# A two-layer graph block on one core: where the start-up loads are issued, and the height of V's bias matmul

### Which function is being tuned?

```python
h = relu(layernorm(x))
for l in (0, 1):                       # graph layers
    a = softmax(h @ h.T / sqrt(384)) * adj
    attn = a / (a.sum(-1) + 1e-10)
    ctx = (attn * upper) @ (h @ wl[l].T + bl[l]) + diag(attn) * (h @ ws[l].T + bs[l]) \
        + (attn * lower) @ (h @ wr[l].T + br[l])
    h = relu(layernorm(ctx) * ln_w[l] + ln_b[l])
x = x + h
h = relu(layernorm(x))                 # attention, 12 heads of 32
q, k, v = h @ Wq + bq, h @ Wk + bk, h @ Wv + bv
s = q @ k.T / sqrt(32) + beta * adj, where adj > 0, else a very negative number
x = x + softmax(s) @ v
```

### What does the change do?

Biases and normalisation constants of layer 0 are issued by SyncE in step 3, after the first transposing transfer, instead of in step 0. The last three weights (Wq, Wk, Wv) are issued together in step 5 once three splits are done, instead of one each in steps 5, 6 and 7; the attention constants go behind them from step 4. The splits of the weights move between steps 1 and 6 on ScalarE and VectorE. V's bias matmul takes 128 rows, 64 with the high half and 64 with the low one, times 1/64. Four pairs of waits that stand side by side are exchanged.

```diff
--- before.py
+++ after.py
@@ -91,7 +91,7 @@
     kT = [[sb(f"kT_{s}_hi", [128, KT, S], F16), sb(f"kT_{s}_lo", [128, KT, S], F16)] for s in range(2)]
     v_half = [[sb(f"v_{s}_hi", [128, D], F16), sb(f"v_{s}_lo", [128, D], F16)] for s in range(2)]
 
-    bv_part, bv_ones = sb("bv_part", [64, D], F16), sb("bv_ones", [64, 128], F16)
+    bv_part, bv_ones = sb("bv_part", [128, D], F16), sb("bv_ones", [128, 128], F16)
     adj_bias = two("adj_bias", [128, S])
     adj_cut = adj_bias
     scores = two("scores", [128, ROWS, KT, S])
@@ -210,8 +210,6 @@
                     sp.dma_start(x_in[0][i][:, :], rows_of(x, i)).then_inc(x_loaded[0][i], 16)
                 for i in range(2):
                     sp.dma_start(adj_in[0][i][:, :], rows_of(adj, i)).then_inc(adj_loaded[0][i], 16)
-                load_biases(0)
-                load_norm_constants(0)
             if on[11]:
                 if not all(on):
                     sp.wait_ge(y_out_made, n[11])
@@ -221,22 +219,19 @@
                     sp.wait_ge(low_made[0], n[3])
                     sp.wait_ge(proj_done[0][SELF], n[5])
                 transpose_halves(hT[0][p[3]], halves[0][p[3]], hT_landed[0][p[3]])
+            if is_step(t, 3):
+                load_biases(0)
+                load_norm_constants(0)
             if is_step(t, 4):
                 load_weights(sp, 3, 6)
                 for i in range(2):
                     sp.dma_start(adj_in[2][i][:, :], rows_of(adj, i)).then_inc(adj_loaded[2][i], 16)
                 load_biases(1)
                 load_norm_constants(1)
+            if is_step(t, 5):
+                sp.wait_ge(w_lo_made, 3)
+                load_weights(sp, 6, 9)
                 load_attention_constants()
-            if is_step(t, 5):
-                sp.wait_ge(w_lo_made, 1)
-                load_weights(sp, 6, 7)
-            if is_step(t, 6):
-                sp.wait_ge(w_lo_made, 2)
-                load_weights(sp, 7, 8)
-            if is_step(t, 7):
-                sp.wait_ge(w_lo_made, 3)
-                load_weights(sp, 8, 9)
             if on[5]:
                 sp.dma_start(adj_in[1][p[5]][:, :], rows_of(adj, t - 5)).then_inc(adj_loaded[1][p[5]], 16)
             if on[7]:
@@ -386,8 +381,8 @@
                 context(bank[7], deltaT[1][p[5]], proj[1][p[5]], ctx_done[1])
             if on[8]:
                 pe.wait_ge(pT_landed[2][p[8]], loads[8])
+                pe.wait_ge(pT_landed[3][p[8]], loads[8])
                 pe.wait_ge(pT_landed[1][p[8]], loads[8])
-                pe.wait_ge(pT_landed[3][p[8]], loads[8])
                 pe.wait_ge(pT_landed[0][p[8]], loads[8])
                 apply_probs(bank[0], p[8], pv_done)
             if on[2]:
@@ -441,7 +436,7 @@
             nc.scalar.activation(bqk[:, :, :], bqk[:, :, :], ACT.Copy, scale=W_SCALE).then_inc(bqk_scaled, 1)
 
         def split_bv():
-            nc.scalar.activation(bv_part[:, :], bv_rows[0:64, :], ACT.Copy, scale=W_SCALE).then_inc(bv_hi_made, 1)
+            nc.scalar.activation(bv_part[:, :], bv_rows[:, :], ACT.Copy, scale=W_SCALE).then_inc(bv_hi_made, 1)
 
         def high_columns(dst, b, j, made):
             for m in range(KT):
@@ -481,19 +476,20 @@
                 act.wait_ge(h_made[0], n[1])
                 nc.scalar.activation(halves[0][p[1]][:, HI, :], h_rows[0][p[1]][:, :], ACT.Relu).then_inc(high_made[0], 1)
             if is_step(t, 1):
-                split_weights(0, 3)
+                split_weights(0, 1)
+            if is_step(t, 2):
+                split_weights(1, 2)
                 scale_bias3(0)
-            if is_step(t, 3):
+                split_weights(2, 3)
+            if is_step(t, 4):
                 split_weights(3, 6)
                 scale_bias3(1)
-            if is_step(t, 4):
-                split_weights(6, 7)
+            if is_step(t, 5):
+                split_weights(6, 8)
                 scale_bqk()
-                split_bv()
-            if is_step(t, 5):
-                split_weights(7, 8)
             if is_step(t, 6):
                 split_weights(8, 9)
+                split_bv()
             if on[6]:
                 act.wait_ge(x_mid_made, n[6])
                 nc.scalar.activation(sq_junk[2][:, :], x_mid[(t - 6) % 3][:, :], ACT.Square, bias=row_sum[2][p[6]][:, :],
@@ -611,7 +607,7 @@
 
         def split_bv():
             dve.wait_ge(bv_hi_made, 1)
-            nc.vector.scalar_tensor_tensor(bv_part[32:64, :], bv_rows[32:64, :], W_SCALE, bv_part[32:64, :],
+            nc.vector.scalar_tensor_tensor(bv_part[64:128, :], bv_rows[64:128, :], W_SCALE, bv_part[64:128, :],
                                            ALU.mult, ALU.subtract).then_inc(bv_made, 1)
 
         def low_columns(dst, b, j, made):
@@ -837,8 +834,8 @@
                 if not all(on):
                     pool.wait_ge(delta_made[0], n[9])
                 denominator(den[0][p[9]], e_sum[0][p[9]], delta_sum[0][p[9]], den_made[0], den_sq_made[0], n[9])
+                pool.wait_ge(sq_sum_made[0], n[9])
                 pool.wait_ge(den_sq_made[0], n[9])
-                pool.wait_ge(sq_sum_made[0], n[9])
                 nc.gpsimd.tensor_scalar(var_eps[0][p[9]][:, :], sq_sum[0][p[9]][:, :], 1.0 / D ** 3, den[0][p[9]][:, 1:2],
                                         ALU.mult, ALU.add).then_inc(veps_made[0], 1)
                 pool.wait_ge(veps_made[0], n[9])
@@ -851,8 +848,8 @@
                 pool.wait_ge(veps_made[2], n[11])
                 nc.gpsimd.tensor_tensor(rstd[2][p[11]][:, :], var_eps[2][p[11]][:, :], neg_half[:, :],
                                         ALU.pow).then_inc(rstd_made[2], 1)
+                pool.wait_ge(neg_mean_made[2], n[11])
                 pool.wait_ge(rstd_made[2], n[11])
-                pool.wait_ge(neg_mean_made[2], n[11])
                 nc.gpsimd.tensor_scalar(h_rows[1][p[11]][:, :], x_mid[(t - 11) % 3][:, :], neg_mean[2][p[11]][:, :], rstd[2][p[11]][:, :],
                                         ALU.add, ALU.mult).then_inc(h_made[1], 1)
             if on[10]:
@@ -881,7 +878,7 @@
         nc.gpsimd.memset(ident[:, :], 0.0).then_inc(memsets_made, 1)
         nc.gpsimd.memset(tri[:, :, :], 1.0).then_inc(memsets_made, 1)
         nc.gpsimd.memset(neg_half[:, :], -0.5).then_inc(memsets_made, 1)
-        nc.gpsimd.memset(bv_ones[:, :], 1.0 / 32).then_inc(memsets_made, 1)
+        nc.gpsimd.memset(bv_ones[:, :], 1.0 / 64).then_inc(memsets_made, 1)
         pool.wait_ge(memsets_made, 4)
         nc.gpsimd.affine_select(out=ident[:, :], in_=ident[:, :], compare_op=ALU.not_equal, fill=1.0, base=0,
                                 pattern=[[-1, 128]], channel_multiplier=1).then_inc(fills_made, 1)
```

### What did one profiled run look like?

One profiled execution on the slowest core, in us unless ns is written; L12 is line 12 of the kernel. 1 busy time (PEld: TensorE's weight loads), 2 busy tenths in 40 slices (PEclk: granted clock), 3 DMA queues, 4 the chain that ended last, 5 costly groups with the idle time before them and its releaser, 6 DMA issues.

```text
span 1294.6 us, 39770 instructions
## 1 busy us (share of the span) xinstructions
PE 1244.7 (96%) x14144; PEld 846.4 (65%) x14144; DVE 1166.2 (90%) x4490; ACT 955.9 (74%) x3982; POOL 510.9 (39%) x972
## 2 busy tenths in 40 slices
PE   4889999999999999999999999999999999999984
PEld 2466766666676676676666666676666666667662
DVE  4579999999999999999999999999999999999995
ACT  6367777777777777777777777777777777777685
POOL 2353433443443444344343343343343344343230
PEclk9989999999999999999999999999999999999997
DMA  8336556456556546556555556545555655654665
GB/s 243 109 64 112 103 116 123 104 114 121 111 110 122 114 106 126 109 113 120 114 109 122 114 105 121 118 106 117 118 108 115 118 113 112 122 109 98 107 106 98
DMA packets 420022, 148.50 MB, mean 115 GB/s; under 512 B 365808, under 2 KB 419824, under 8 KB 419824
## 3 DMA queue, kind: packets, MB, share of 16 engines
q1 hardware_dynamic: 418624, 144.20, 54.8%
q10 hardware_dynamic: 1200, 1.77, 0.4%
HBM read 45.22 MB, written 12.58 MB: 45 GB/s over the span
## 4 chain that ended last, share of the span: by engine, by line
PE 91%; ACT 3%; SPq 2%; DMA 2%; DVE 1%; issue 0%; POOL 0%; DVEq 0%; POOLq 0%
PE bank L286 42%; PE bank L303 14%; PE bank L295 7%; PE bank L318 6%; PE bank L319 6%; PE bank L312 5%; PE bank L335 3%; PE bank L326 3%; PE bank L342 2%; PE bank L292 1%; ACT probs L453 1%; DMA bias<-in_L_gnn_bs 1%; PE bank L368 1%; PE bank L380 1%; SPq L196 1%
## 5 line engine op out<-in xcount | busy, mean ns | idle before, releaser
L286 PE MATMUL bank<-w_hi,hT 128*128 128x384 f16 x2304 | 618.5, 329 | 0.0
L286 PE MATMUL bank<-w_lo,hT 128*128 128x384 f16 x1152 | 378.2, 328 | 0.0
L286 PEld LDWEIGHTS bank<-w_hi,hT 128*128 128x128 f16 x2304 | 227.0, 99 | 139.5 <-issue 4.0
L453 ACT ACTIVATE probs<-scores,s_nbias 128x128 f32<-128x128 f32 x768 | 295.9, 388 | 0.0
L863 POOL TENSOR_SCALAR adj_bias<-adj_in 128x128 f32<-128x128 f32 x64 | 50.8, 794 | 425.0 <-DVE s_max L625 424.8
L303 PE MATMUL bank<-hT,w_hi 128*128 128x128 f16 x2304 | 199.8, 219 | 0.0
L303 PE MATMUL bank<-hT,w_lo 128*128 128x128 f16 x1152 | 196.3, 219 | 0.0
L303 PEld LDWEIGHTS bank<-hT,w_hi 128*128 128x128 f16 x2304 | 179.7, 98 | 7.8
L625 DVE CUSTOM_DVE_ANT_0 scores<-bank,adj_bias 128x128 f32<-128x128 f32 x768 | 175.6, 283 | 0.8 <-PE bank L326 0.8
L286 PEld LDWEIGHTS bank<-w_lo,hT 128*128 128x128 f16 x1152 | 113.6, 99 | 57.8 <-issue 2.8
L453 ACT ACTIVATION_READ_ACCUMULATOR probs<-scores,s_nbias 128x1 f32 x768 | 144.9, 189 | 0.0
(11 more groups left out here) (124 smaller groups left out, 2973.4 us busy)
## 6 DMA issues: line engine op xcount, KB each, us to landing
x_in<-in_x SPq DMA_DIRECT2D x128, 192.0 KB, 2.6
adj_in<-in_adj SPq DMA_DIRECT2D x192, 64.0 KB, 2.0
out<-w_room SPq DMA_DIRECT2D x64, 192.0 KB, 2.3
probsT<-prob_halves SPq DMA_TRANSPOSE x256, 2.8
hT<-halves SPq DMA_TRANSPOSE x192, 2.6
w_room<-in_L_gnn_Wl ACTq DMA_DIRECT2D x1, 576.0 KB, 4.9
w_room<-in_L_gnn_Wr ACTq DMA_DIRECT2D x1, 576.0 KB, 6.8
w_room<-in_L_gnn_Ws ACTq DMA_DIRECT2D x1, 576.0 KB, 9.2
```

The source lines that it names most:

```text
L286: last = nc.tensor.matmul(dst[:, 0:D], h[:, a, k, :], w_part[b][:, n, k, :], start=(k == 0 and (a, b) == (HI, HI)), stop=(k == KT - 1 and ...
L453: last = nc.scalar.activation(probs[s][:, r, k, :], scores[s][:, r, k, :], ACT.Exp, bias=s_nbias[s][:, r, k:k + 1], scale=A_SCALE, accum_o ...
```

### How long did it take before?

| | before |
|---|---|
| time, median of 3 runs | 1298.47 us (1297.46 to 1299.39) |
| profiled execution: time, span | 1296.49 us, 1294.6 us |
| TensorE matmul busy | 1244.7 us (96%) |
| VectorE busy | 1166.2 us (90%) |
| ScalarE busy | 955.9 us (74%) |
| GpSimd busy | 510.9 us (39%) |
| matmul busy in 0 to 20, 20 to 40, 40 to 60, 60 to 80 us | 4.53, 16.21, 17.08, 14.12 us |
| matmul busy in 100 to 1280 us | 1169.81 of 1180 us |
| mean granted TensorE clock | 0.988 |
| chain of waits, share of TensorE | 91% |
| one steady loop step (the score matmuls' end at 642.36 to that at 661.61 us) | 19.25 us |

### Faster or slower?

Faster: a run takes 1.8% less time than it did.

The kernel after takes 1275.49 us (median of 4 runs, 1275.38 to 1276.07), the kernel before 1298.76 us (median of 4, 1297.46 to 1299.39). The ratio is 0.9823 with a 95% interval of 0.9806 to 0.984, or 23 us less.

What follows compares the result with a forecast made beforehand. TensorE was taken to bound the kernel from about 76 us on. From 1298.5 us, 12.8 us for the steady part and 10 us net for the start-up were taken off: 1275.7, rounded to 1276 us, range 1266 to 1286.

Steps and rivals of the forecast that it cites:

- The steady part: In each loop step, V's bias matmul at 128 rows saves 0.20 us, times 64: 12.8 us.
- The ramp: Before about 76 us, counted once: earlier weights and later biases save net 10 us, the least certain term.
- about 8 us of Wk and Wv: In the start-up, Wk and Wv issued at step 5 land before their splits, saving about 8 us of waits.
- 2 us back for Wq: In the start-up, Wq's split also waits for Wk and Wq is issued before the attention constants: 2 us lost.
- I count 4 us there: In the start-up, item 1's normalisation and transposition no longer stand behind the biases, and SyncE's step 4 is shorter: 4 us.
- nearly the same end: At step 2, ScalarE still waits for the later-issued biases, and that wait ends nearly when it did before.

### Why was the prediction right, and what in it was not?

The whole: forecast were 1276 us, measured 1275.5 us, inside the range of 1266 to 1286. The main cause of the outcome is in two parts. V's bias matmul with 128 rows instead of 64 shortens each steady step from 19.25 to 19.04 us; with that alone the kernel took 1286.95 us against 1298.88. The three attention weights issued together let the first steps go 9.9 us faster; with that alone it took 1287.97 us against 1300.89.

The steady part was forecast as 0.20 us a step, 64 times, 12.8 us. A step fell by 0.21 us. Between the first and the last bias matmul 11.6 us went; 60 of the 63 distances fell by 0.21 us each, 12.6 us together, and the last three, 37.2 us before and 38.2 us after, gave 1.0 us back. The mechanism held too: a second matmul of 64 rows beside the first added 0.16 us to a step and not 0.27, so it is the change of height that costs, and not the 64 rows. The two rows of starts that carried the estimate, 0.20 against 0.11 us ahead of the bias matmul and 0.27 against 0.16 us behind it, were enough for it. The Trainium skill, TensorEngine Tiling (Array Packing), section Tiling Modes, under Key Properties, states that "Changing tiling mode (not just tile) drains the TensorE". The traces agree: at both changes the next weight load is held back to the start of its own matmul, with 0.22 and 0.17 us of idle loader in the kernel before (0.22 and 0.32 us with two matmuls of 64 rows), and the price here is 0.09 to 0.11 us each.

The ramp was forecast as 10 us net and measured as 9.1, but this sum came out by errors that cancel, and that it fits so well is luck.

- The step "about 8 us of Wk and Wv", with "2 us back for Wq", was too small: issuing the three together gave 9.9 us net, by a run with that change alone. The lengths of two transfers in the chain, 4.30 and 4.10 us, were taken as the price. But in the kernel before Wv's load stood in SyncE's queue behind a wait for the rows between the two networks, and ScalarE idled 8.47 us for it and 2.64 us for Wk's. From Wq's split to Wk's 2.7 us went, and from there to Wv's 9.4 us. The wait of the engine, not the length of the transfer, is nearer to what can be had. TensorE, which stood idle 5.88 us in that wait, also had a granted clock of 0.50 (1.2 GHz instead of 2.4) from 65.1 to 71.9 us; nine matmuls took 2.88 us there and 1.46 us at full clock, so by estimate about 1.4 of the 9.9 us are the clock's, which the prediction has no term for. The 2 us back for Wq don't show: its transfer took 4.2 us from issue to landing with the other two behind it as without, and in the kernel after ScalarE doesn't wait for it.
- The step "I count 4 us there" for the later constants and the shorter step 4 of SyncE was near for what the constants alone gave: with the constants at the front again and the rest as after, the first bias matmul starts 3.0 us later (in one execution of each, where kernels with the same start-up differ by up to 2.1 us). Its reason was partly off: the scaling of the biases did not keep nearly the same end, it starts at 16.04 us instead of 12.51, and what makes good for it is that the rows of the next items no longer queue behind the constants (8.01 us for one transfer with the constants at the front).
- Left out altogether was the spreading of the splits. Layer 1's splits in step 4 instead of 3 cost 4.4 us: with them put back the kernel took 1272.06 us and the first bias matmul started at 73.2 us instead of 77.6. In step 3 they fill time in which ScalarE waits anyway; in step 4 they stand in the chain of waits with 3.16 us on ScalarE and 3.81 us on VectorE, and TensorE is granted 0.50 of its clock from 47.6 to 51.0 us, which with them put back it is not.

The three measured terms, 9.9 + 3.0 - 4.4 = 8.5 us, come near the 9.1 us of the ramp, though they were taken on different neighbours (the first on the kernel before, the others on the kernel after) and each first start scatters by a microsecond or two. What the later splits of layer 0 and of V, the attention constants behind the weights and the exchanged waits do in the ramp was not run by itself; by this sum it is little.

### What carries over to other kernels?

On a TensorE that is busy throughout, look at the distance of starts around each matmul of another height than its neighbours: one matmul of 64 rows among ones of 128 cost 0.2 us more than an equal one of 128 rows, in every step. The kernel after still has such a place: the score matmuls of 32 rows start 0.26 us (664.49 to 664.75) after the matmul of 128 rows ahead of them, where 0.16 us is usual. In a start-up, ask of each load what its queue waits for ahead of it, and measure the wait of the engine that needs it; and leave work such as a split where the engine is idle anyway, since moved one step later it stood in the chain of waits and cost 4.4 us.

### What did the runs show of the hardware that was not expected?

The ruler is very steady and the end is not. The mean of 47 steady steps is 19.25 us in each of the three kernels with one matmul of 64 rows, and 19.04 us in each of the four with 128 (19.05 in one of them). The last three distances between bias matmuls together took 37.2 us before, 38.2 us after and up to 41.4 us in the others. The very last one was 11.40 us after, 13.29 us with the height changed alone and 14.56 us with the splits put back, with no change in that part of the program. The difference is mostly TensorE's clock: 54 matmuls of the query and key projections stand in the chain of waits there and took 3.03, 4.40 and 5.58 us in the three, with a granted clock of 1.00, 0.69 and 0.53 in their stretches. In the steady steps TensorE is hardly ever idle and the granted clock is 1.00; the stretches of 0.50 lie in the first 74 us and in the last 55, where it waits for others, and they fall differently in each execution. So a gain of a few microseconds is read more surely from such a ruler than from the whole time.

A transfer of 192 KB that takes 2.6 us by the median of all took 8.01 us behind five equal ones that copy one row to 128 partitions. The Trainium skill, DMA: Bandwidth & Descriptors, section Queues, rings and completion order, states that a queue's ring is worked off in packets while the engines go round the queues; that rows behind constants of their own queue come late is what the traces show (8.01 us with them in front, and the rows at work at 10.47 us without them).
